# Three VectorE operations instead of five in each step of a scan, and its decay factors made one step sooner

## The edit

VectorE multiplies pairs 0, 1 and 2 in one operation and adds the drive to them in one operation; the addition for pair 3 comes last. The semaphore `h` now counts once a step, and who needs pair 3 too waits for `h3`. The first quad of chunk c is made in the last step of chunk c - 2 and the k-th in step 2k - 1 of chunk c - 1 (for the second chunk in steps 0, 2, 4, 6, 8, 9, 11, 13).

```diff
--- before.py
+++ after.py
@@ -1189,11 +1189,10 @@
             return bank[:, b:b + 2, :].rearrange("p k c -> p (k c)").rearrange("p (i d) -> p i d", d=n)
 
 
+
         QUADS = FILLS // QD
-
-        def quads_by(tt):
-
-            return min(QUADS, tt // 2 + 1)
+        QUAD_AT = {CH * (c - 1) + 2 * k - 1: c * QUADS + k for c in range(2, NCH) for k in range(QUADS)}
+        QUAD_AT.update({s_: QUADS + k for k, s_ in enumerate((0, 2, 4, 6, 8, 9, 11, 13))})
 
         def padded_head(act, g):
             act.wait_ge(xt_ready, unit_no("a3", g) + 1)
@@ -1275,7 +1274,7 @@
                 for pair in (0, 2, 1, 3):
                     pg, pp = divmod(pair, 2)
                     if s_ and pp == 0:
-                        pe.wait_ge(ss["h"], 2 * s_ - 1 + pg)
+                        pe.wait_ge(ss["h3" if pg else "h"], s_)
                     rows = slice(64 * pg, 64 * pg + ROWS_K)
                     m = pe.matmul(bank[:, 4 + pg, pp * DI:(pp + 1) * DI], b_stat[rows, sc % 2, 2 * tq + pp, :],
                                   u_mov[rows, sc % 2, 2 * tq + pp, :], start=True, stop=True)
@@ -1284,7 +1283,7 @@
             def read_out(s_):
 
                 c, tt = divmod(s_, CH)
-                pe.wait_ge(ss["h"], 2 * (s_ + 1))
+                pe.wait_ge(ss["h3"], s_ + 1)
                 if tt in (0, 8):
                     pe.wait_ge(ss["cs"], 4 * c + 2 + 2 * (tt // 8))
                 if tt == 0 and c >= 2:
@@ -1329,9 +1328,8 @@
                 c, tt = divmod(s_, CH)
                 if s_:
                     read_out(s_ - 1)
-                if c + 1 < NCH:
-                    for k in range(quads_by(tt - 1) if tt else 0, quads_by(tt)):
-                        fill_quad((c + 1) * QUADS + k)
+                if s_ in QUAD_AT:
+                    fill_quad(QUAD_AT[s_])
                 if s_ + 1 < SEQ:
                     drive(s_ + 1)
                 if c and tt == 4:
@@ -1390,7 +1388,7 @@
                 act.wait_ge(ss["arg"], QD * k + dg + 1)
                 if kb == 0 and dg == 0:
                     if c >= 2:
-                        act.wait_ge(ss["h"], 2 * CH * (c - 1))
+                        act.wait_ge(ss["h3"], CH * (c - 1))
                     else:
                         for q in range(2):
                             act.wait_ge(ss[f"st_u{q}" if c else f"st{q}"], 16 * (PARTS if c else STORES) * 2)
@@ -1410,12 +1408,11 @@
                     decays(k, dg)
             for s_ in range(SEQ):
                 c, tt = divmod(s_, CH)
-                if c + 1 < NCH:
-                    for k in range(quads_by(tt - 1) if tt else 0, quads_by(tt)):
-                        for dg in range(QD):
-                            decays((c + 1) * QUADS + k, dg)
                 if c and tt == 5:
                     take_turned(c - 1)
+                if s_ in QUAD_AT:
+                    for dg in range(QD):
+                        decays(QUAD_AT[s_], dg)
             take_turned(NCH - 1)
             head_scalar(act, unit_no("f3", 0), 7)
 
@@ -1589,15 +1586,15 @@
                 if s_ >= 2:
                     dve.wait_ge(ss["y"], s_ - 1)
 
-                for n, of in enumerate((slice(0, 2), slice(2, 3))):
-                    if s_:
-                        dve.wait_ge(ss["h"], 2 * s_ - 1 + n)
-                    dve.tensor_tensor(hstate[:, s_ % 2, of, :], hstate[:, (s_ + 1) % 2, of, :], decay[c % 2][:, of, tt // 2, :, tt % 2], ALU.mult)\
-                       .then_inc(ss["ah"], 1)
+                of = slice(0, 3)
+                if s_:
+                    dve.wait_ge(ss["h"], s_)
+                dve.tensor_tensor(hstate[:, s_ % 2, of, :], hstate[:, (s_ + 1) % 2, of, :], decay[c % 2][:, of, tt // 2, :, tt % 2], ALU.mult)\
+                   .then_inc(ss["ah"], 1)
                 dve.wait_ge(ss["b"], s_ + 1)
                 drives = bank[:, 4:6, :].rearrange("p k c -> p (k c)").rearrange("p (a d) -> p a d", d=DI)
-                for of, ready, done in ((3, "ah3", "h3"), (slice(0, 2), "ah", "h"), (slice(2, 3), "ah", "h")):
-                    dve.wait_ge(ss[ready], s_ + 1 if of == 3 else 2 * s_ + 1 + of.start // 2)
+                for of, ready, done in ((slice(0, 3), "ah", "h"), (3, "ah3", "h3")):
+                    dve.wait_ge(ss[ready], s_ + 1)
                     now = state(s_, of)
                     dve.tensor_tensor(now, drives[:, of, :], now, ALU.add).then_inc(ss[done], 1)
 
@@ -1754,7 +1751,7 @@
                 if dg == 1 and c + 1 < NCH:
                     bring_c(c + 1)
                 if c == NCH - 1 and dg == 0:
-                    sp.wait_ge(ss["h"], 2 * CH * (NCH - 1))
+                    sp.wait_ge(ss["h3"], CH * (NCH - 1))
                     load("f3")
```

## The computation

```python
dt = softplus(ssm[..., -1:] + dt_bias)
A = -exp(A_log)
def step(h, inp):
    xt, Bt, Ct, dtt, det = inp
    ...
    A_bar = exp(A[None] * dtt[:, :, None])
    h = A_bar * h + dtt[:, :, None] * Bt[:, None, :] * xt[:, :, None]
    yt = einsum('bdn,bn->bd', h, Ct)
    return (h, yt)
_, ys = scan(step, h0, xs)      # 256 steps
```

## The kernel as it stood

| what | value |
|---|---|
| time, median of 3 runs (lowest to highest) | 2253.41 us (2245.42 to 2255.29) |
| the profiled execution: time, span | 2251.43 us, 2249.6 us |
| token loop: first and last multiplication of `advance` start at | 1352.4 us, 1978.8 us |
| 1380 to 1979 us (599 us): busy PE, DVE, ACT, POOL | 563.37, 584.25, 246.36, 251.86 us |
| the same stretch: granted TensorE clock | 0.50 of full speed |
| additions of `advance` (L1602) on VectorE over the span | 316.3 us busy, x683 recorded |
| multiplications of `advance` (L1595) on VectorE | 274.2 us busy, x512 |
| idle time before the latter | 41.9 us, of it 32.1 until ScalarE (15 times, the longest 27.7) and 9.7 until TensorE |

### Profiler output for the unedited kernel

How to read it: one execution, slowest core, us unless ns; L and a number is a source line. 1 busy time by engine, 2 the same in 40 slices (tenths; PEclk the granted TensorE clock), 3 DMA queues, 4 the chain that set the end, 5 groups by cost and what they waited for, 6 DMA issues and landing times.

```text
span 2249.6 us, 42377 instructions
## 1 busy us (share of the span) xinstructions
PE 1936.6 (86%) x15732; PEld 1171.9 (52%) x15732; DVE 1391.2 (62%) x4000; ACT 888.0 (39%) x1526; POOL 397.7 (18%) x459
## 2 busy tenths in 40 slices
PE   4899987888877778899998637999999999889997
PEld 3577665555554555567776422333333333247776
DVE  5646346776567455522333737999999999933332
ACT  2444333443432444344432553444444444233332
POOL 1400000000000000000001332344444444410000
PEclk8899997888988787899999865555555555579999
DMA  5000021222202223200000453222222121300000
GB/s 182 1 1 0 0 61 37 60 51 40 86 0 61 48 55 61 51 1 0 0 0 19 136 121 49 52 45 47 49 45 53 41 55 40 107 4 5 5 5 5
DMA packets 181415, 94.43 MB, mean 42 GB/s; under 512 B 97824, under 2 KB 175056, under 8 KB 180432
## 3 DMA queue, kind: packets, MB, share of 16 engines
q1 hardware_dynamic: 180456, 92.13, 17.0%
q10 hardware_dynamic: 816, 0.39, 0.1%
HBM read 68.62 MB, written 23.49 MB: 41 GB/s over the span
## 4 chain that ended last, share of the span: by engine, by line
PE 41%; issue 25%; DVE 21%; DMA 5%; ACT 3%; SPq 2%; POOL 2%; DVEq 0%; POOLq 0%; ACTq 0%
PE bank L873 11%; PE bank L856 9%; DVE arena L1602 6%; DVE arena L1595 5%; PE bank L1294 3%; DVE arena L538 3%; PE bank L1264 2%; PE bank L1280 2%; DMA arena<-k_scr 2%; DMA arena<-arena 2%; PE bank L505 2%; ACT arena L1399 2%; PE bank L620 1%; SPq L777 1%; PE bank L1214 1%
## 5 line engine op out<-in xcount | busy, mean ns | idle before, releaser
L873 PEld LDWEIGHTS bank<-arena 128*128 128x128 f32 x3520 | 426.5, 199 | 55.5 <-issue 38.0
L873 PE MATMUL bank<-arena 128*128 128x128 f32 x3520 | 433.0, 283 | 14.8 <-DVE y L1091 12.9
L856 PE MATMUL bank<-normed_t,arena 128*128 128x512 f32 x896 | 413.3, 610 | 5.5 <-DVE arena L1020 4.4
L1399 ACT ACTIVATE arena<-bank 128x512 f32<-128x512 f32 x512 | 264.9, 604 | 348.3 <-PE bank L1264 348.0
L1088 DVE SCALAR_TENSOR_TENSOR y<-bank,gates,y 128x128 f32<-128x128 f32 x480 | 135.1, 345 | 335.8 <-PE bank L873 333.3
L1602 DVE TENSOR_TENSOR arena<-bank,arena 128x256 f32<-128x256 f32 (+1 forms) x683 | 316.3, 515 | 0.6 <-PE bank L1280 0.6
L1595 DVE TENSOR_TENSOR arena<-arena 128x512 f32<-128x512 f32 (+1 forms) x512 | 274.2, 577 | 41.9 <-ACT arena L1399 32.1
L1294 PE MATMUL bank<-arena 128*32 128x256 f32 x1878 | 275.9, 633 | 0.6 <-DVE arena L1602 0.6
L957 ACT ACTIVATE arena<-bank,f_b 128x512 f32<-128x512 f32 x256 | 174.6, 689 | 246.3 <-PE bank L856 244.3
L856 PEld LDWEIGHTS bank<-normed_t,arena 128*128 128x128 f32 x896 | 168.5, 196 | 188.4 <-issue 177.8
L538 DVE TENSOR_REDUCE arena<-bank 128x2 f32<-128x512 f32 (+1 forms) x256 | 148.0, 620 | 130.5 <-PE bank L508 85.6
(11 more groups left out here) (286 smaller groups left out, 2299.6 us busy)
## 6 DMA issues: line engine op xcount, KB each, us to landing
arena<-q_scr SPq DMA_DIRECT2D x48, 192.0 KB
arena<-k_scr SPq DMA_DIRECT2D x48, 192.0 KB
arena<-dtp_scr SPq DMA_DIRECT2D x192, 48.0 KB
arena<-up_scr SPq DMA_DIRECT2D x128, 72.0 KB
arena<-bp_scr SPq DMA_DIRECT2D x128, 36.0 KB
arena<-in_f_up SPq DMA_DIRECT2D x2, 2048.0 KB
arena<-in_f_down SPq DMA_DIRECT2D x2, 2048.0 KB
q_scr<-arena SPq DMA_DIRECT2D x8, 384.0 KB, 2.5
```

The costliest lines, as they stand in the source:

```text
L856: pe.matmul(bank[:, u % 4, :], up[:, u * P:(u + 1) * P], normed_t[:, :], start=True, stop=True)\
L873: m = pe.matmul(bank[:, 4 + i % 2, t_ * D:(t_ + 1) * D], hidden(k, i, f, slice(t_ * P, (t_ + 1) * P)), down[:, (h0 + f) * D:(h0 + f + 1) * ...
L1399: act.activation(to, bank[:, dg, :].rearrange("p (d x u) -> p x d u", d=8, u=2), ACT.Exp).then_inc(ss["decay"], 1)
```

## A guess before measuring

VectorE was taken to set the pace in the token loop. The terms, -28 (fewer operations) + 28 (dependence) + 112 (meeting GpSimd) - 13 (waits), sum to +99 us, giving 2352 us, range 2300 to 2385.

## Measured

Change in run time: +1.3%.

The changed kernel took 2277.53 us (median of 4 runs, 2269.90 to 2277.64) against 2249.41 us for the kernel before in the same comparison: ratio 1.0128, 95% interval 1.0100 to 1.0156. It is 28 us slower, where 2352 us had been forecast.

What follows compares the result with a forecast made beforehand.

Steps and rivals of the forecast that it cites:

- Two operations less save 0.055 us each: VectorE's token loop: three operations instead of five give 0.11 us a step, 28 us saved over 256 steps.
- A dependent pair costs 0.11 us more than an independent one: Wide addition right behind its multiplication: pitch 1.26 us against 1.15, adding 28 us and cancelling the saving.
- VectorE's multiplication and GpSimd's meet in every step at 0.52 us: Fourth pair's addition, now last, releases GpSimd as VectorE's SBUF multiplication begins: 125 us over 240 other steps.
- Tail operations (the extra ones at the end of a step) shorten the overlap: Steps with a VectorE tail operation: shorter overlap with GpSimd, so the meeting's 125 us was taken as 112.
- The earlier quads and hidden waits bring 13 us: Chunk heads and TensorE: earlier quads end the 0.31 us head wait, longer steps hide TensorE; some 13 us go.
- The rival: Two multiplications meet without cost, at 0.74 and 1.02 us; only 13 us of waits go: 2240 us; no separate chance.

## Review

### Why the prediction was wrong

The forecast was 2352 us for the changed kernel, 99 us more than before. It took 2277.53 us, 28 more than the kernel before (2249.41). The direction was right, the size not; and at 1.3% the slowdown is smaller than the 2% from which a change counts as slower, while the forecast had given "same" a chance of 0.04.

**The main cause of the slowdown is GpSimd's turn ahead of VectorE's wide multiplication.** The fourth pair's addition releases GpSimd's multiplication; put last in the step, in most steps it releases it within 0.3 us of the start of VectorE's own multiplication, which reads SBUF like GpSimd's. Where VectorE starts first its multiplication takes 0.95 us and GpSimd's 1.32; where GpSimd is first it is 0.73 for GpSimd and 1.47 for VectorE. In three steps of each chunk of 16 (steps 3, 4 and 12) VectorE has an extra operation (gating or layer norm, 0.33 us) in between, GpSimd starts 0.07 to 0.10 us ahead, and the multiplication takes 1.46 to 1.50 us instead of 0.95. With the extra operations moved between the two additions the kernel took 2251.99 us, 1.0021 of the kernel before instead of 1.0128, and a chunk 38.79 us instead of 40.37: 24 of the 28 us over 15 chunks. With the additions in their old order and everything else of the change kept, it took 2242.26 us, 0.9987 of the kernel before.

The steps of the prediction:

- *Two operations less save 0.055 us each.* Right. The wide addition holds VectorE for 0.87 to 0.88 us in place of 0.94 for two.
- *A dependent pair costs 0.11 us more than an independent one.* Right in kind, too small here. The wide addition starts 1.06 us after its multiplication, an operation of that size without dependence 0.87 us after: 0.19. The pair ahead of the loop had one wait, the addition has two, for the drive term and then for the multiplication. With the two waits exchanged the distance fell to 0.98 us where the multiplication ends last, so 0.11 is the dependence and 0.08 the order of the waits. Savings and dependence do not cancel: a plain step (no extra operation of VectorE, no wait for another engine) went from 2.20 to 2.26 us. In the steps of a chunk that no other effect touches this sums to about 0.45 us.
- *VectorE's multiplication and GpSimd's meet in every step at 0.52 us.* **This step failed.** That they meet was right: GpSimd's multiplication takes 1.32 us where it took 0.74. That VectorE pays for it was wrong in 12 of 16 steps, where it is ahead, by 0.05 to 0.26 us, and takes 0.93 to 0.96 us. In step 8 GpSimd is 0.49 us ahead and VectorE takes 1.07 us, but it then waits another 0.31 us for TensorE, so that these 0.12 us cost nothing. The figure came from the chunk heads (the first step of each chunk) of the kernel before, where VectorE had two operations and GpSimd got in at the seam between them; the rows there read 0.55 us for VectorE and 0.50 for GpSimd. With the multiplication split in two again and the rest of the change kept, the kernel took 2394.59 us and a plain step 2.87 us instead of 2.26: the forecast cost is real for two operations and absent for one. The trace of the kernel before already held this: at such a chunk head GpSimd had started 0.05 us after VectorE, and its 1.24 us end 0.60 us after the end of VectorE's *first* operation, which took 0.69 us as elsewhere, while the second took 0.96. So GpSimd waited for one operation and VectorE's other one waited for GpSimd. I read them as both being slowed alike.
- *Tail operations (the extra ones at the end of a step) shorten the overlap, so those steps cost less.* Wrong side. Steps behind the three long ones are the only ones of the changed kernel in which the meeting costs a step time, since they let GpSimd start first. The term was 112 us; measured are 1.58 us in each of 15 chunks, 24 us.
- *The earlier quads and hidden waits bring 13 us.* The waits at the chunk heads went (0.50 and 0.36 us in the first and last step), but new ones came in steps 6 and 8 (0.37 and 0.38 us), where the making of a quad now stands behind another task in TensorE's queue, the turn or the projection of the finished chunk's output. With the quads moved alone the kernel took 0.9981 (0.9963 to 1.0000) of its time; with the old quads in the changed kernel a chunk took 40.20 us instead of 40.37. This part is about even. Also, part of the gain at the head is due to the single multiplication: in the changed kernel with the old quads the first step took 2.27 us, not 2.76.
- *The rival (they meet free of cost, 2240 us)* came close for plain steps (2.26 us against 2.20) and missed the three long multiplications, the dearer dependence and TensorE's waits.

In sum for one chunk: 1.58 us for the long multiplications (from 40.37 to 38.79 us with the extra operations moved), and the remaining 0.14 us against 38.65 is a balance: first and last step -0.86, TensorE's waits in steps 6 and 8 +0.73, step 12 -0.21 (the kernel before had a shorter meeting of its own there, 1.28 us for its two multiplications against 1.02 elsewhere, with another operation of GpSimd), the eleven others +0.45.

The Trainium skill, SBUF — State Buffer, in its section on the two separate sides of SBUF, says that VectorE and GpSimd share one pair of ports under an exclusive lock: whoever starts first, among a VectorE operation with two SBUF inputs and a GpSimd operation that reads SBUF, has the pair for the whole instruction, and the other blocks. This case's traces agree: 0.95 and 1.32 us one way round, 1.47 and 0.73 us the other, and no conflict with the additions, whose one input is in PSUM (0.74 us for GpSimd under them). By that rule the collision would have been priced at zero for VectorE in a plain step.

The Trainium skill, VectorE: DVE Perf Modes, in its rules for kernel authors, advises for chained operations to lower their count and not the number of semaphores. Fewer operations did help here, by some 0.055 us each. But the waits were not free, and there the measurement decides: one on the operation right before cost 0.11 us, and a badly ordered second wait 0.08 us.

### What to carry to other kernels

When two engines contend, ask who starts first and whether the later one can get in at a seam, before pricing the meeting: the same work cost VectorE nothing (it first), 0.5 us (GpSimd first) or 0.6 us a step (two operations in place of one), by order and by number of operations alone. In this kernel the best place for what releases GpSimd's SBUF work was where VectorE's next operation reads PSUM (2242.26 us); where it must come right before VectorE's own SBUF operation, no short operation should stand between (2251.99 us without, 2277.53 with). Merging operations removes the independent work that hid a dependence: count the dependent pairs before and after, not only the instructions.

### What was not expected of the hardware

- The order of two waits ahead of one VectorE operation counts: with the wait that is satisfied last in second place the operation started 0.10 to 0.11 us after what it waited for, with that wait in first place 0.03 to 0.04 us. It holds whether the multiplication or TensorE's drive term came last (TensorE's ends are modelled by the profile). The runs show this for one pair of waits in one place, and not why.
- GpSimd waited for VectorE to the end of its instruction and then took about 0.60 us, less than the 0.74 us that it takes alone, as if part of its time had passed during the wait.
- A seam between two VectorE operations is not always taken. A GpSimd operation that started 0.16 us after the first of two got in between them in 13 of 15 chunks of the kernel before, and in none of 15 with only the decay factors made earlier. Why is open.
